# Tables staged in rooms that are free until the first products, and five look-ups in place of nine in the first half

## What was changed

- **Rooms.** A new buffer `stage` lies over `z_hi`, `z_lo`, `h_hi` and `h_lo`, which nothing uses before the first half's layers. It gives three more rooms for tables; only tables 7 and 8 (counted from 0) wait for a room. The weights arrive in `stage` too, after five tables have been split.
- **First half.** Only features 2, 5, 8, 10 and 23 are looked up; 1, 7, 9 and 13 are gathered, 21 features and six batches a tile. The roundings and splits of the tables stand at fixed steps (`UPPER_AT`, `LOWER_AT`), the last of them before the last eviction of tile 0.
- **Halves 3, 5 and 7.** Feature 9 is gathered: eight look-ups, and 18 gathered features a tile in five batches.
- **Order.** The split of a half's products (S) stands ahead of the last round of the next tile's products rather than behind it. The looks left over are now yielded at the end of the half.
- **Last tile.** Its pair layouts are issued on three queues (SyncE, GpSimd, ScalarE) rather than two.
- **Indices.** They are loaded one tile at a time, three tiles ahead, rather than 14 tiles at once.

```diff
+FIRST = 5
+ALSO, ALSO_IN = 9, (3, 5, 7)
+def looked_in(h):
+    return LF[:FIRST] if h == 0 else [f for f in LF if f != ALSO or h not in ALSO_IN]
+LOOKS = [(h, f) for h in range(HALVES) for f in looked_in(h)]
 IDS = 3
-LATE_TABLES = NL // 4 * 4
+ROOM_OF = {7: 5, 8: 6}
+BEFORE_WEIGHTS = 4
+UPPER_AT = {(0, 0): [2], (1, 0): [3], (1, 1): [4], (2, 0): [5], (3, 0): [6], (3, 1): [7], (4, 1): [8]}
+LOWER_AT = {(0, 0): [1], (1, 0): [2], (1, 1): [3], (2, 1): [4], (3, 0): [5], (4, 0): [6, 7, 8]}
+FIRST_BATCHES = [(0, 3, 6, 9), (12, 15, 18, 21), (16, 19, 22, 25), (11, 14, 17, 20), (1, 4, 7), (13, 24)]
 BATCHES = [(0, 3, 6), (12, 15, 18, 21), (16, 19, 22, 25), (11, 14, 17, 20), (4, 24)]
-NB = len(BATCHES)
+ALSO_BATCHES = [(0, 3, 6, 9), (12, 16, 20, 24), (4, 11, 18, 25), (15, 17, 19, 21), (14, 22)]
 RING = 6
-DEEP = max(len(b) for b in BATCHES)
+DEEP = max(len(b) for b in FIRST_BATCHES + BATCHES + ALSO_BATCHES)
+def tile_batches(t):
+    return FIRST_BATCHES if t < HALF else ALSO_BATCHES if t // HALF in ALSO_IN else BATCHES
+ALL_BATCHES = [b for t in range(TILES) for b in tile_batches(t)]
...
-LAST_SP, LAST_POOL = BANDS[0::2], BANDS[1::2]
+LAST_SP, LAST_POOL, LAST_ACT = BANDS[0::3], BANDS[1::3], BANDS[2::3]
...
 def first_steps():
-    turns = iter([("T", 0, b) for b in range(NB)])
-    for n in range(2 * NL):
-        yield ("L", *divmod(n, 2))
-        if n >= 7 and n % 2 == 1:
-            step = next(turns, None)
-            if step:
-                yield step
-    yield from turns
+    for n in range(FIRST):
+        yield "L", n, 0
+        if n == FIRST - 1:
+            yield "T", 0, n
+        yield "L", n, 1
+        yield "T", 0, n + n // (FIRST - 1)
...
+    looks = iter([("L", v, e) for v in looks_of(h + 1) for e in range(2)])
...
     for r in range(ROUNDS):
+        if h > 0 and r == ROUNDS - 1:
+            for t in range(KZ):
+                yield "S", h - 1, t
         yield "G", a, r
-    if h > 0:
-        for t in range(KZ):
-            yield "S", h - 1, t
...
+        with ExitStack() as start:
+            stage = sb("stage", [P, (2 * K1 + 2 * N1) * HS], F32, start)
         late = xt[:, SLOTS - 1, :, :, :].rearrange("p g f q -> p (g f q)")
         room = PARTS * 2 * D
         early = gram[:, :, :].rearrange("p c g -> p (c g)")
-        arriving = [x[0:LP, i * room:(i + 1) * room] for x in (early, late) for i in range(2)]
-        w1z_in = late[:, 0:KZ * H1].rearrange("p (c n) -> p c n", c=KZ)
-        w1d_in = late[:, KZ * H1:K1 * H1]
-        w2_in = late[:, K1 * H1:K1 * H1 + N1 * H2].rearrange("p (c n) -> p c n", c=N1)
+        arriving = [x[0:LP, i * room:(i + 1) * room] for x, i in
+                    ((early, 0), (early, 1), (stage, 0), (stage, 1), (stage, 2), (late, 0), (late, 1), (late, 0), (late, 1))]
+        w1z_in = stage[:, 0:KZ * H1].rearrange("p (c n) -> p c n", c=KZ)
+        w1d_in = stage[:, KZ * H1:K1 * H1]
+        w2_in = stage[:, K1 * H1:K1 * H1 + N1 * H2].rearrange("p (c n) -> p c n", c=N1)
...
+        z_hi = sb("z_hi", [P, K1, HS], F32R)
+        z_lo = sb("z_lo", [P, K1, HS], F32R)
+        h_hi = sb("h_hi", [P, N1, HS], F32R)
+        h_lo = sb("h_lo", [P, N1, HS], F32R)
...
             def load_table(i):
                 f = LF[i]
-                if i >= len(arriving):
-                    sp.wait_ge(s_table_lo, i - len(arriving) + 1)
+                if i in ROOM_OF:
+                    sp.wait_ge(s_table_lo, ROOM_OF[i] + 1)
                     sp.sem_inc(s_load_open, 1)
                 for p0, p1 in ((0, 112), (112, LP)):
                     sp.dma_start(table_arrives(i)[p0:p1, :],
                                  tables[f].rearrange("(p k) d -> p (k d)", p=LP)[p0:p1, :]).then_inc(s_table[i], 16)
-            sp.dma_start(idx[:, 0, :], ids[0:P, :]).then_inc(s_idx[0], 16)
+            load_idx(sp, 0)
             for i in range(NL):
                 if i < IDS:
                     load_ids(sp, i)
-                else:
+                elif i < FIRST:
                     next_ids(sp, i)
+                elif i == FIRST + 2:
+                    next_ids(sp, FIRST)
                 load_table(i)
                 if i == IDS:
-                    sp.dma_start(idx[:, 1, :], ids[P:2 * P, :]).then_inc(s_idx[1], 16)
+                    load_idx(sp, 1)
+            load_idx(sp, 2)
+            for v in range(FIRST + 1, FIRST + IDS):
+                next_ids(sp, v)
             load_dense(sp, 0)
-            sp.dma_start(idx[:, 2:TILES, :], ids[2 * P:B, :].rearrange("(t p) f -> p t f", p=P)).then_inc(s_idx[2], 16)
-            sp.wait_ge(s_table_lo, LATE_TABLES)
+            sp.wait_ge(s_table_lo, BEFORE_WEIGHTS + 1)
             sp.sem_inc(s_load_open, 1)
             sp.dma_start(w1z_in, w1z).then_inc(s_weights, 16)
             sp.dma_start(w1d_in, w1[PAIRS:PAIRS + D, :]).then_inc(s_weights, 16)
             sp.dma_start(w2_in, w2.rearrange("(c p) n -> p c n", p=P)).then_inc(s_weights, 16)
-            for v in range(NL, NL + IDS):
-                next_ids(sp, v)
             with nc.allow_non_contiguous_dma(reason="small vectors, one value per partition"):
-                sp.dma_start(w3s[:], w3.rearrange("(c p) o -> p (c o)", p=P)).then_inc(s_weights, 16)
-                sp.dma_start(b1s[:], b1.rearrange("(c p) -> p c", p=P)).then_inc(s_weights, 16)
-                sp.dma_start(b2s[:], b2.rearrange("(c p) -> p c", p=P)).then_inc(s_weights, 16)
+                sp.dma_start(w3s[:], w3.rearrange("(c p) o -> p (c o)", p=P)).then_inc(s_small, 16)
+                sp.dma_start(b1s[:], b1.rearrange("(c p) -> p c", p=P)).then_inc(s_small, 16)
...
+                if kind == "G" and i == 0 and n + 3 < TILES:
+                    sp.wait_ge(s_turned, batch_no(n, 0) + 1)
+                    sp.sem_inc(s_load_open, 1)
+                    load_idx(sp, n + 3)
...
-                    pe.wait_ge(s_xt, (t + 1) * NB)
-                    pe.wait_ge(s_look_taken, (t // HALF + 1) * NL)
+                    pe.wait_ge(s_xt, batch_no(t + 1, 0))
+                    pe.wait_ge(s_look_taken, looks_of(t // HALF)[-1] + 1)
...
-                if v == NL:
-                    act.wait_ge(s_w_lo, 3)
+                h, f = LOOKS[v]
+                if v == FIRST:
+                    act.wait_ge(s_table_lo, NL)
...
-                    act.wait_ge(s_table_lo, NL)
+                    act.wait_ge(s_table_lo, 2)
...
+                if h == 0:
+                    act.wait_ge(s_w_lo, 3)
...
-                    if i == 0 and 2 <= n + 2 < NL:
-                        upper_table(n + 2)
-                    elif i == 1:
+                    if i == 1:
                         take_lookup(n)
-                        if n == NL - 1:
+                        if n == FIRST:
                             upper_weights()
+                    for j in UPPER_AT.get((n, i), []):
+                        upper_table(j)
...
+                    if n == HALVES - 1 and i == 0:
+                        open_pairs(act, TILES - 1)
+                        lay_out_pairs(act, TILES - 1, LAST_ACT, s_pairs[1])
...
-            lower_table(0)
             for e in range(2):
                 mask(0, e)
+            lower_table(0)
             for kind, n, i in steps():
                 if kind == "L":
-                    if n + 1 < NL and i == 0:
-                        lower_table(n + 1)
-                    if n + 1 < LOOKS:
+                    lowered = LOWER_AT.get((n, i), [])
+                    if i == 0:
+                        for j in lowered:
+                            lower_table(j)
+                    if n + 1 < len(LOOKS):
                         mask(n + 1, i)
-                    if n == NL - 1 and i == 1:
+                    if i == 1:
+                        for j in lowered:
+                            lower_table(j)
+                    if n == FIRST and i == 1:
                         lower_weights()
                 elif kind == "S":
                     split_input(n, i)
```

More of the change, by code:

```diff
@@ L57 @@
 PARTS = max(PART.values())
-LOOKS = HALVES * NL
-IDS = 3
-LATE_TABLES = NL // 4 * 4
+FIRST = 5
[3 more added lines that the diff above has]
+LOOKS = [(h, f) for h in range(HALVES) for f in looked_in(h)]
+IDS = 3
+ROOM_OF = {7: 5, 8: 6}
[3 more added lines that the diff above has]
+FIRST_BATCHES = [(0, 3, 6, 9), (12, 15, 18, 21), (16, 19, 22, 25), (11, 14, 17, 20), (1, 4, 7), (13, 24)]
 BATCHES = [(0, 3, 6), (12, 15, 18, 21), (16, 19, 22, 25), (11, 14, 17, 20), (4, 24)]
-NB = len(BATCHES)
+ALSO_BATCHES = [(0, 3, 6, 9), (12, 16, 20, 24), (4, 11, 18, 25), (15, 17, 19, 21), (14, 22)]
 RING = 6
-DEEP = max(len(b) for b in BATCHES)
+DEEP = max(len(b) for b in FIRST_BATCHES + BATCHES + ALSO_BATCHES)
+def tile_batches(t):
+    return FIRST_BATCHES if t < HALF else ALSO_BATCHES if t // HALF in ALSO_IN else BATCHES
+ALL_BATCHES = [b for t in range(TILES) for b in tile_batches(t)]
 BANDS = list(range(NF, 0, -KZ))
-LAST_SP, LAST_POOL = BANDS[0::2], BANDS[1::2]
```

(76 more changed lines are left out.)

## What the kernel has to compute

```python
e = jnp.stack([tbl_0[ids[:, 0]], ..., tbl_25[ids[:, 25]]], axis=1)      # (2048, 26, 128)
combined = jnp.concatenate([e, r_dense_x[:, None, :]], axis=1)          # (2048, 27, 128)
z = jnp.einsum('bfd,bgd->bfg', combined, combined)[:, TRIU_I, TRIU_J]   # (2048, 351)
h = jnp.concatenate([z, r_dense_x], axis=1)                             # (2048, 479)
h = jnp.maximum(h @ W_top1 + b_top1, 0.0)                               # 512
h = jnp.maximum(h @ W_top2 + b_top2, 0.0)                               # 256
y = h @ W_top3                                                          # (2048, 1)
```

## Baseline

| | before |
|---|---|
| median of 3 runs | 436.71 us (436.65 to 438.34) |
| the profiled execution | 437.6 us |
| its span | 435.8 us, mean granted TensorE clock 0.968 |
| TensorE busy | 378.8 us (87%) |
| GpSimd busy | 271.9 us (62%) |
| VectorE busy | 236.6 us (54%) |
| ScalarE busy | 191.8 us (44%) |
| moved by DMA | 44.21 MB, mean 101 GB/s |
| chain of waits, share of the span | TensorE 74%, DMA 8%, ScalarE 5%, VectorE 5% |

### Profiler output for the unedited kernel

How to read it: one execution, slowest core, us unless ns; L and a number is a source line. 1 busy time by engine, 2 the same in 40 slices (tenths; PEclk the granted TensorE clock), 3 DMA queues, 4 the chain that set the end, 5 groups by cost and what they waited for, 6 DMA issues and landing times.

```text
span 435.8 us, 8704 instructions
## 1 busy us (share of the span) xinstructions
PE 378.8 (87%) x3184; PEld 360.7 (83%) x3184; DVE 236.6 (54%) x719; ACT 191.8 (44%) x437; POOL 271.9 (62%) x286
## 2 busy tenths in 40 slices
PE   0657778898999999999999999999999999988637
PEld 0656677898999899989999899989998999887536
DVE  3978837562756455673567366736666456511011
ACT  2333353245453555345443554355444554455313
POOL 6777704757577766777477757775677757770120
PEclk9988889899999999999999999999999999999959
DMA  7788703544344443344343334443334434331110
GB/s 169 197 214 193 231 10 91 108 97 96 94 94 110 101 115 85 92 112 111 76 110 101 98 91 107 104 105 99 85 92 120 111 74 108 91 85 30 33 19 0
DMA packets 36339, 44.21 MB, mean 101 GB/s; under 512 B 18351, under 2 KB 28913, under 8 KB 36298
## 3 DMA queue, kind: packets, MB, share of 16 engines
q1 hardware_dynamic: 27178, 25.55, 21.3%
q0 software_dynamic: 9120, 18.11, 19.8%
HBM read 38.08 MB, written 5.55 MB: 100 GB/s over the span
## 4 chain that ended last, share of the span: by engine, by line
PE 74%; DMA 8%; ACT 5%; DVE 5%; SPq 3%; issue 3%; POOL 1%; POOLq 0%; ACTq 0%; DVEq 0%
PE look_ps L456 30%; PE gram_ps L472 22%; PE shared_ps L480 6%; PE shared_ps L481 5%; PE shared_ps L482 5%; DMA gram<-in_tbl 5%; PE turn_ps L440 5%; DVE masks L675 4%; ACT xt L579 2%; SPq L326 2%; PE shared_ps L510 2%; DMA products<-gram 1%; DVE z_lo L662 1%; DMA pairs<-products 1%; ACT table_hi L545 1%
## 5 line engine op out<-in xcount | busy, mean ns | idle before, releaser
L422 POOL DMA_INDIRECT rows<-in_tbl,idx x272 | 266.4, 980 | 123.1 <-issue 80.8
L675 DVE TENSOR_SCALAR masks<-ids_b,row_no 125x256 fp32r<-125x256 int32 x640 | 195.8, 372 | 72.7 <-PE look_ps L456 59.8
L456 PE MATMUL look_ps<-masks,table_hi 125*128 125x256 f32 x640 | 173.1, 303 | 32.9 <-DVE masks L675 15.9
L456 PE MATMUL look_ps<-masks,table_lo 125*128 125x256 f32 x640 | 163.8, 289 | 0.0
L456 PEld LDWEIGHTS look_ps<-masks,table_hi 125*128 125x128 f32 x640 | 125.9, 197 | 40.3 <-issue 27.9
L456 PEld LDWEIGHTS look_ps<-masks,table_lo 125*128 125x128 f32 x640 | 126.3, 197 | 0.0
L472 PE MATMUL gram_ps<-xt 128*104 128x104 f32 x1024 | 103.2, 259 | 4.5 <-ACT gram L591 2.4
L472 PEld LDWEIGHTS gram_ps<-xt 128*104 128x104 f32 x1024 | 100.1, 175 | 8.4 <-ACT xt L569 5.0
L591 ACT COPY gram<-gram_ps 104x832 f32<-104x832 f32 x64 | 54.5, 852 | 72.5 <-PE gram_ps L472 71.9
L569 ACT COPY xt<-turn_ps 128x512 f32<-128x512 f32 (+2 forms) x80 | 42.1, 527 | 31.8 <-PE turn_ps L440 30.3
L480 PE MATMUL shared_ps<-z_hi,w_hi 128*128 128x256 f32 x128 | 38.1, 298 | 14.9 <-DVE z_lo L662 14.9
(11 more groups left out here) (35 smaller groups left out, 188.5 us busy)
## 6 DMA issues: line engine op xcount, KB each, us to landing
ids_b<-in_ids_t SPq DMA_DIRECT2D x72, 125.0 KB
products<-gram SPq DMA_DIRECT2D x62, 84.5 KB
rows<-in_tbl,idx POOLq DMA_INDIRECT x272
gram<-in_tbl SPq DMA_DIRECT2D x3, 448.0 KB
gram<-in_tbl SPq DMA_DIRECT2D x2, 560.0 KB
xt<-in_tbl SPq DMA_DIRECT2D x2, 560.0 KB
dense_x<-in_dense_t SPq DMA_DIRECT2D x8, 128.0 KB, 2.4
xt<-in_tbl SPq DMA_DIRECT2D x2, 448.0 KB
```

The source lines that it names most:

```text
L422: pool.indirect_dma_start(rows[:, m % RING, k, :], None, tables[f], bass.IndirectOffsetOnAxis(ap=idx[:, t, f:f + 1], axis=0),).then_inc(s_ ...
L456: last = nc.tensor.matmul(look_ps[:, 0:HS], (table_hi, table_lo)[part][:, table_at[f] + e * PART[f] + k, :], masks[:, e, k, :], start=firs ...
L675: last = nc.vector.tensor_scalar(masks[:, e, k, :], ids_b[:, v % IDS, :], row_no[:, row_kind[LOOKED[f]], at:at + 1], None, ALU.is_equal)
```

## A guess before measuring

The prediction took TensorE to bound the kernel and summed 6.6 us (look-ups) + 11.5 (first products) - 1 (transposes, weights' cover) + 1 (third queue) = 18 us, giving 418.5 us, range 412 to 427.

## Timing with the edit

The edit saved 1.6% of the run time.

| | before | after |
|---|---|---|
| median of 20 runs | 438.35 us (434.97 to 443.05) | 432.84 us (427.99 to 438.36) |
| ratio to before | | 0.9844, 95% interval 0.9814 to 0.9874 |
| forecast | | 418.5 us (412 to 427), 18 us off |
| the profiled execution | 437.6 us, span 435.8 us | 428.0 us, span 426.2 us |
| TensorE busy | 378.8 us | 360.5 us |

The ratio is 1.6% of 437 us, 6.8 us; it counts fast executions alone, which leaves out nine of the changed kernel's 20 that took over 1.5% more than its fastest, and the medians of all 20 differ by 5.5 us. The profiled execution is the fastest of the 20, some 5 us under the median, so its trace shows more gain than the kernel usually has.

The account below looks back on a forecast made before the run.

Parts of the forecast that it names:

- TensorE bounds the kernel: Steady stretch: TensorE is busy for 48.8 of 50 us, GpSimd for 34.7 and VectorE for 29.7.
- 10.5 us for the start: Start: first products 11.5 us earlier, less 1 us for extra transposes and a thinner cover for the weights.
- Three look-ups, 6.6 us net: Later halves: three look-ups of feature 9 less save 7.3 us; six transposes at 0.11 us each come back.
- The price of a look-up (2.43 us): A look-up is 20 matmuls; ten such matmuls take 1.21 us on the chain.
- First products 11.5 us earlier: Start: first products at 42 us instead of 53.5 us, with all nine tables still arriving first.
- The 42 us: Start: the time at which the first products were forecast to begin, 11.5 us earlier than before.
- A thinner cover for the weights, 1 us: Start: extra transposes and less work covering the weights were to return 1 us of the gain.
- Four look-ups less in the first half: Start: 9.7 us less TensorE work before the first products.
- The third queue at the end, 1 us: End: one queue's pair stores took 2.38 us for two issues; a third queue should save 1 us.
- The way to end slower: Shared DMA, ScalarE blocked on a late table and tile-1 gathers starve TensorE: about 440 us; chance of slower 0.02.
- The starvation that I named: Tile 1: its gathers, 21 rather than 17, starve TensorE until the gain is gone, about 440 us.

Follow-up runs that it names:

- second trace: The changed kernel run once more without any edit, timed beside the kernel before: 432.8 us, ratio 0.9851, traced at 430.2 us.

## Afterwards

### Why the prediction was right about the direction and wrong about the size

The kernel became 6.8 us faster (ratio 0.9844, 0.9814 to 0.9874), where 18 us were forecast. The main cause of the shortfall is that loads which TensorE needs stood late in SyncE's in-order queue: with the dense rows issued early, the splits of the weights spread and the index rows issued by ScalarE, the changed kernel took 417.2 us (ratio 0.9555), 19.4 us below the kernel before.

The gain that there was came from the start and from the stretch behind it. In the changed kernel's second trace (430.2 us, near its usual time) the second half's first products begin at 98.4 us against 101.3 us before, and the stretch from there to the end of the last products takes 302.4 us against 307.1 us. Two parts of the change were taken back alone. With the products of a half split behind the next tile's products again the kernel took 434.5 us (ratio 0.9932), so the earlier split gave 3.8 us by the ratios and 2.5 to 3.1 us by the medians of all executions. With three look-ups of feature 9 put back it took 434.2 us (0.9916), so leaving them out gave 3.1 us by the ratios and 1.4 us by the medians beside each other. The new rooms and the index loads of one tile at a time were never taken back alone, so what they give by themselves is open; nor was the spreading of the weights taken out of the three repairs.

- **TensorE bounds the kernel.** True before: it had 74% of the chain of waits. The step that failed is that it would go on doing so when its work shrinks. After the change it had 52%, SyncE's queue 14% (3% before) and DMA 15% (8%). SyncE issues four stores, waits for them, issues nine pair layouts (8.5 us in one trace), and then the index row for a mask. Before the change the index rows came late less often: VectorE waited 10.9 us for index rows from 50 to 376 us, and 19.5 us after. With these rows issued by ScalarE the changed kernel took 428.3 us (ratio 0.9795), a gain that its interval alone does not prove. With the start repaired as well (dense rows early, weights spread) it took 417.2 us (0.9555) against 426.9 us (0.9765) with the rows left on SyncE's queue. Those 9.2 us are the queue's. In that trace the second half's first products begin 12.8 us earlier than before the change and the stretch behind them is 7.7 us shorter, where the forecast had 10.5 us for the start and 6.6 us for the look-ups. So the sum comes out near its size only with three repairs that it did not have, and the stretch's 7.7 us hold the earlier split too, which it had at nothing. The Trainium skill, DMA: Bandwidth & Descriptors, section "Issuing engines are not separate DMA queues", says that issuing from several engines saves only the time that the sequencer takes to initiate a DMA, which it calls usually small relative to the DMA itself. One issue is small beside its transfer here too (0.79 us on ScalarE's queue ahead of a transfer of 4.45 us), but nine in a row on SyncE's queue hold the next load back by 8.5 us.
- **Three look-ups, 6.6 us net.** They gave 3.1 us by the ratios, and less by the medians (1.4 us) and by the waits. The price of a look-up (2.43 us) stands on the chain; what I left out is that look-ups are also the filling between two turns. With eight look-ups instead of nine the last two turns of the half stand back to back and each waits 0.8 us for ScalarE to empty the one buffer: 4.6 us in 6 waits, and none in the kernel that looks feature 9 up everywhere. Less 4.6 us, 6.6 us would be 2.0. TensorE's waits for masks from 100 to 376 us are longer too (6.9 against 3.6 us); all waits there are 6.3 us longer in sum, which would leave 0.3 us. So how much of the 3.1 us is real stays open.
- **First products 11.5 us earlier.** They began 5.9 us earlier in one trace and 4.0 in the other (47.6 and 49.5 us against 53.5). The 42 us were placed, not added up: four look-ups are 9.7 us. I had let the first products wait for the last table only. The last eviction of tile 0 also needs the dense rows, and those stood in SyncE's queue behind the last table, which waited for a room until 34.7 us. They were issued at 36.8 us and landed 9.9 us later, while TensorE waited 8.0 us. Issued at 9.7 us instead, they bring the first products to 44.3 us and the kernel to 427.2 us (0.9747), 4.2 us better than the change alone. The new rooms did not help here: with them and all nine look-ups the first products began at 54.3 us.
- **A thinner cover for the weights, 1 us.** In the trace TensorE waited 4.8 us for a mask there, where before it had waited 2.9 us for masks up to the second half: the splits of the weights (3.7 us on VectorE) used to run under the first products and now stand ahead of a mask. With the dense rows early the wait was 5.1 us; spreading the splits then left 3.3 us of it, now for an index row behind SyncE's pair layouts, and no gain in time (426.9 against 427.2 us).
- **Four look-ups less in the first half.** With all nine back, and the new rooms kept, the kernel took 431.8 us (0.9888, 0.9827 to 0.9950), although its first products began only at 54.3 us. Whether these four look-ups gave anything in the changed kernel stays open; up to some 2 us fit the numbers.
- **The third queue at the end, 1 us.** From the end of the last products to the rounding of the pairs it took 11.84 us after and 11.83 us before. ScalarE's three issues and a transfer of 4.45 us took the place of GpSimd's two issues (2.38 us) and a transfer of 3.42 us.
- **Left out of the sum.** I gave the earlier split no term. TensorE waited 0.4 us for it in each half (2.3 us in 6 waits), which explains 2 of its 2.5 to 3.8 us; the rest is not accounted for.
- **The way to end slower.** The starvation that I named did not come through the gathers: apart from 6.3 us in the first 60 us TensorE never waited for gathered rows. It came through SyncE, and cost a part of the gain and not all of it.

### What to carry to other kernels

When an engine with 74% of the chain loses work, follow the next chain before pricing the gain: the issues of one in-order queue between two dependent steps, here mostly 0.64 to 0.87 us each, with the waits in front of them. Order a queue by when its loads are needed, and put small, urgent loads on a queue where no wait for a room and no long row of issues stands ahead of them. Work taken off the bounding engine may have been the cover of someone else's latency, as the look-ups were between the turns.

### What the runs showed of the hardware

A small load is not quick while the tables arrive. The 128 KB of dense rows took 9.9 us from issue to landing when issued at 36.8 us and 10.8 us when issued at 9.7 us. In the kernel before, the first of its eight such loads took 7.7 us, and the median of the eight is 2.4 us. What the early issue gained is its 27 us head start, not a faster load.

A wait of TensorE costs twice. After the 8.0 us wait its first 64 products took 7.95 us, where the last 64 took 6.13 us at a granted clock of 1.00. The stretches around them in the kernel after (busy us as above, granted clock third from the end):

```profile
38.00:51.00 13.00, 5.02 (x27) 4.62 (x27) 4.02 (x10) 2.90 (x8) 10.26 (x10) 0.50 0.79 207
52.00:60.00 8.00, 7.35 (x69) 7.00 (x68) 2.59 (x8) 4.99 (x8) 6.02 (x7) 1.00 0.28 78
```

TensorE is busy for 5.0 of the 13 us up to 51 us, and there the clock is 0.50, so the products from 47.6 to 51 us ran at 1.2 GHz and not at 2.4. The Trainium skill, TensorE: Matmul & The Clock Gate, section "What's actually happening", calls the throttled state the default and says that activity releases it; the trace agrees, with 0.50 in the stretch of waits and 1.00 behind it.
